# Eight small graphs per core: three products split into high and low parts, epsilon folded into the variance, the last bias on GpSimd, the last residual on TensorE, and a new order of calls

### Which function is being tuned?

```python
x: (64, 128, 256); adj: (64, 128, 128)          # adj is the adjacency of each graph
x = layernorm(x + L0(x, adj))    # Xw = x @ Wv + bv; e = leaky(sj + si + ab); alpha = adj * exp(e)
                                 # T = alpha / rowsum(alpha); relu(sum over k=0..2 of T^k x @ Wk[k] + bk[k])
x = layernorm(x + L1(x, adj))    # 8 heads of 32: Xp = x @ Wp + bp; Xc = Xp @ C^T
                                 # relu(tanh(adj * (Xc Xp^T)) Xp)
x = layernorm(x + L2(x, adj))    # q, k = split(x @ Wqk^T); w = softmax over rows(sum(qk^T/8 * adj)); w * (x @ Wv^T)
x = layernorm(x + L3(x, adj))    # relu(adj @ x @ W1 + b1); relu(adj @ x @ W2 + b2); adj @ x @ W3 + b3
# layernorm(x) = (x - mean) / sqrt(var + 1e-5) over the 256 features
```

### Which lines change?

The products with `W_P` (layer 1), `W_QKV` (layer 2) and `W_S1` (layer 3) are cut in two calls: the terms with the high part of the rows, which wait for that part alone, and the terms with the low part. Epsilon becomes a third group of statistics, with a count of 0 and a sum of squares of 256 times epsilon, which `bn_aggr` adds in; `norm_eps` is gone. The last bias comes by a broadcast load to all partitions, and GpSimd adds it to the residual (`c_x3b`); the 8 matmuls with `ones_r` that added it are gone. For the last lane TensorE also adds the residual, by a product with the identity in fp32, and VectorE reads the statistics and the rows from PSUM, without `c_sum`. All 22 warm-up products come first. The lists of calls of all engines are written in another order, which is shown only in part here.

```diff
+        stats = sb("stats", [P, LANES, 4, G, 9])
+        lanes = [Lane(n, ps, stats, sb) for n in range(LANES)]
...
+                for p0 in (0, DH):
+                    sp.dma_start(bias_raw[p0:p0 + 3, :], bk[:, 0:D]).then_inc(bias_loaded, 16)
+            def load_b3():
+                sp.dma_start(b3_rows[:], bk[0:1, D:2 * D].broadcast_to([P, D])).then_inc(b3_loaded, 16)
...
+            load_b3()
+            load_weights(4)
...
+            def high_rows(dst, hi, b, at, width, start):
+                for c in range(C):
+                    w_high, w_low = weights(at, width, c)
+                    pe.matmul(dst, hi[:, c, b, :], w_low, start=start and c == 0, stop=False, skip_group_check=True)
+                    pe.matmul(dst, hi[:, c, b, :], w_high, start=False, stop=False, skip_group_check=True)
+            def low_rows(dst, lo, b, at, width):
+                for c in range(C):
+                    mm = pe.matmul(dst, lo[:, c, b, :], weights(at, width, c)[0], start=False, stop=(c == C - 1),
+                                   skip_group_check=True)
+                return mm
...
-            def turned_times(t, bank, at, hi, lo, done):
+            def turned_high(t, bank, at, hi):
                 for m in range(C):
                     for c in range(C):
-                        mm = product(t.half(bank, m), weight_block(at, c, m), (hi[:, c], lo[:, c]),
-                                     m == 0 and c == 0, c == C - 1)
+                        w_high, w_low = weight_block(at, c, m)
+                        pe.matmul(t.half(bank, m), w_low, hi[:, c], start=(m == 0 and c == 0), stop=False,
+                                  skip_group_check=True)
+                        pe.matmul(t.half(bank, m), w_high, hi[:, c], start=False, stop=False, skip_group_check=True)
+            def turned_low(t, bank, at, lo, done):
+                for m in range(C):
+                    for c in range(C):
+                        mm = pe.matmul(t.half(bank, m), weight_block(at, c, m)[0], lo[:, c], start=False,
+                                       stop=(c == C - 1), skip_group_check=True)
                 mm.then_inc(done, 1)
...
             def a_xpt(t):
                 pe.wait_ge(x1_hi_ready, t.at(1))
+                turned_high(t, 0, W_P, t.x1_hi)
+            def a_xpt_lo(t):
                 pe.wait_ge(x1_lo_ready, t.at(1))
-                turned_times(t, 0, W_P, t.x1_hi, t.x1_lo, xpt_mm)
+                turned_low(t, 0, W_P, t.x1_lo, xpt_mm)
...
+                high_rows(t.bank(b)[:, 0:QKVW], t.x2_hi, b, W_QKV, QKVW, True)
+            def b_qkv_lo(t, b):
                 pe.wait_ge(x2_lo_ready, t.at(1))
-                mm = rows_times(t.bank(b)[:, 0:QKVW], t.x2_hi, t.x2_lo, b, W_QKV, QKVW, True, True)
+                mm = low_rows(t.bank(b)[:, 0:QKVW], t.x2_lo, b, W_QKV, QKVW)
...
+                turned_high(t, 1, W_S1, t.ax_hi)
+            def c_h1_lo(t):
                 pe.wait_ge(ax_lo_ready, t.at(1))
-                turned_times(t, 1, W_S1, t.ax_hi, t.ax_lo, h_pre_mm[1])
-            def high_rows(dst, hi, b, at, start):
-                for c in range(C):
-                    w_high, w_low = weights(at, D, c)
-                    pe.matmul(dst, hi[:, c, b, :], w_low, start=start and c == 0, stop=False, skip_group_check=True)
-                    pe.matmul(dst, hi[:, c, b, :], w_high, start=False, stop=False, skip_group_check=True)
-            def low_rows(dst, lo, b, at):
-                for c in range(C):
-                    mm = pe.matmul(dst, lo[:, c, b, :], weights(at, D, c)[0], start=False, stop=(c == C - 1),
-                                   skip_group_check=True)
-                return mm
+                turned_low(t, 1, W_S1, t.ax_lo, h_pre_mm[1])
...
-                pe.matmul(t.half(b, 0), ones_r[:], bias_rows[:, D:2 * D], start=True, stop=False,
-                          skip_group_check=True)
-                high_rows(t.half(b, 1), t.h2_hi, b, W_S3, False)
+                high_rows(t.half(b, 1), t.h2_hi, b, W_S3, D, True)
...
+            def c_x3b(t, b):
+                pe.wait_ge(x3b_ready, t.at(G, b + 1))
+                pe.matmul(t.half(b, 0), ident[:], t.yb[:, b, :], start=False, stop=False, skip_group_check=True)
             def c_out(t, b):
                 pe.wait_ge(s_ready[3], t.at(G, b + 1))
-                pe.matmul(t.half(b, 0), t.adj[:, b, :], t.s[:, b, :], start=False, stop=True,
+                pe.matmul(t.half(b, 0), t.adj[:, b, :], t.s[:, b, :], start=not t.last, stop=True,
                           skip_group_check=True).then_inc(o_mm, 1)
...
             warm(WARM[0])
+            warm(WARM[1])
+            warm(WARM[2])
             has_weights(0, 0)
             a_xw1(l0, 0, [0])
             a_xw1(l0, 1, [0])
-            warm(WARM[1])
             has_weights(0)
             a_xw1(l0, 0, [1])
             a_xw1(l0, 1, [1])
             start()
             start_bias()
-            warm(WARM[2])
...
             c_s3(l2, 0)
+            c_out(l1, 1)
+            c_s3(l2, 1)
             c_s3_lo(l2, 0)
-            c_s3(l2, 1)
             c_s3_lo(l2, 1)
+            c_s3(l3, 0)
             c_out(l2, 0)
-            c_s3(l3, 0)
+            c_x3b(l3, 0)
+            c_s3_lo(l3, 0)
             c_out(l2, 1)
-            c_s3_lo(l3, 0)
             c_s3(l3, 1)
+            c_x3b(l3, 1)
             c_s3_lo(l3, 1)
             c_out(l3, 0)
             c_out(l3, 1)
...
-            start()
+            xa_hi(l0, [0])
             split_weights(0, 0)
-            xa_hi(l0, [0])
+            split_weights(0, 1)
             xa_hi(l0, [1])
-            split_weights(0, 1)
             split_weights(1, 0)
             split_weights(1, 1)
+            split_weights(1, 2)
             xa_hi(l1)
...
             def norm_stats(n, t, graphs=range(G)):
                 y = (t.ya, t.ya, t.yb, t.yo)[n]
-                dve.wait_ge(y_ready[n], norm_step(n, t, graphs))
+                if n == 3 and t.last:
+                    y = t.ps
+                    dve.wait_ge(o_mm, t.at(G, graphs[-1] + 1))
+                else:
+                    dve.wait_ge(y_ready[n], norm_step(n, t, graphs))
                 for b in graphs:
-                    op = dve.bn_stats(t.st[n][:, b, :], y[:, b, :])
+                    op = dve.bn_stats(t.st[:, n, b, 0:6], y[:, b, 0:D])
                 op.then_inc(st_ready[n], 1)
             def norm_aggr(n, t, graphs=range(G)):
                 dve.wait_ge(st_ready[n], norm_step(n, t, graphs))
+                dve.wait_ge(eps_ready, 2)
                 for b in graphs:
-                    op = dve.bn_aggr(t.mv[n][:, b, :], t.st[n][:, b, :])
+                    op = dve.bn_aggr(t.mv[n][:, b, :], t.st[:, n, b, :])
                 op.then_inc(mv_ready[n], 1)
-            def norm_eps(n, t, graphs=range(G)):
-                part = slice(graphs[0], graphs[-1] + 1)
-                dve.wait_ge(mv_ready[n], norm_step(n, t, graphs))
-                dve.tensor_scalar(t.ve[n][:, part], t.mv[n][:, part, 1], EPS, None, ALU.add).then_inc(ve_ready[n], 1)
             def norm_rows(n, t, graphs=range(G)):
                 y, dst = ((t.ya, t.x1), (t.ya, t.x2), (t.yb, t.x3), (t.yo, t.x4))[n]
+                if n == 3 and t.last:
+                    y = t.ps
                 dve.wait_ge(rs_ready[n], norm_step(n, t, graphs))
                 for b in graphs:
-                    op = dve.tensor_scalar(dst[:, b, :], y[:, b, :], t.mv[n][:, b, 0:1],
+                    op = dve.tensor_scalar(dst[:, b, :], y[:, b, 0:D], t.mv[n][:, b, 0:1],
                                            t.rs[n][:, b:b + 1], ALU.subtract, ALU.mult)
                 op.then_inc(x_ready[n], 1)
...
             def c_sum(t, b):
-                dve.wait_ge(x_ready[2], t.at(1))
+                dve.wait_ge(x3b_ready, t.at(G, b + 1))
                 dve.wait_ge(o_mm, t.at(G, b + 1))
-                dve.tensor_tensor(t.yo[:, b, :], t.bank(b)[:, 0:D], t.x3[:, b, :], ALU.add).then_inc(y_ready[3], 1)
+                dve.tensor_tensor(t.yo[:, b, :], t.bank(b)[:, 0:D], t.yb[:, b, :], ALU.add).then_inc(y_ready[3], 1)
...
             norm_aggr(3, l1, [1])
-            norm_rows(3, l1, [0])
-            norm_eps(3, l1, [1])
-            c_h_lo(l3, 2)
-            c_sum(l2, 0)
-            norm_rows(3, l1, [1])
             norm_stats(3, l2, [0])
             c_sum(l2, 1)
             norm_aggr(3, l2, [0])
             norm_stats(3, l2, [1])
-            c_sum(l3, 0)
+            norm_rows(3, l1, [1])
             norm_aggr(3, l2, [1])
-            norm_eps(3, l2, [0])
+            norm_rows(3, l2, [0])
             norm_stats(3, l3, [0])
-            c_sum(l3, 1)
             norm_aggr(3, l3, [0])
-            norm_eps(3, l2, [1])
             norm_stats(3, l3, [1])
-            norm_eps(3, l3, [0])
             norm_aggr(3, l3, [1])
-            norm_rows(3, l2, [0])
-            norm_eps(3, l3, [1])
             norm_rows(3, l2, [1])
             norm_rows(3, l3, [0])
```

(149 more changed lines are left out.)

227 lines of the change are left out of this document (112 added, 115 removed).

### Where does the old version spend its time?

How to read it: one execution, slowest core, us unless ns; L and a number is a source line. 1 busy time by engine, 2 the same in 40 slices (tenths; PEclk the granted TensorE clock), 3 DMA queues, 4 the chain that set the end, 5 groups by cost and what they waited for, 6 DMA issues and landing times.

```text
span 117.4 us, 2488 instructions; the slowest of 8 cores (115.6 to 117.4 us)
## 1 busy us (share of the span) xinstructions
PE 107.3 (91%) x956; PEld 98.3 (84%) x956; DVE 81.8 (70%) x240; ACT 63.0 (54%) x142; POOL 17.9 (15%) x34
## 2 busy tenths in 40 slices
PE   5989999999999999998999987889999999999920
PEld 5989999999998988997778865688999999999700
DVE  0225334767969939964979689998797856349992
ACT  2626036332593845665385694286549586986400
POOL 6000700000210300010130002220202300005360
PEclk9999599999999999999999999999999999999995
DMA  2999999300000000000000000000000000000405
GB/s 64 200 268 317 281 287 224 125 0 0 3 6 0 0 0 6 0 3 6 0 0 0 0 6 0 0 0 8 0 0 0 0 6 0 0 0 0 149 30 179
DMA packets 5462, 6.35 MB, mean 54 GB/s; under 512 B 838, under 2 KB 4166, under 8 KB 5452
## 3 DMA queue, kind: packets, MB, share of 16 engines
q1 hardware_dynamic: 5020, 5.68, 16.4%
q10 hardware_dynamic: 432, 0.53, 2.2%
HBM read 5.16 MB, written 1.05 MB: 53 GB/s over the span
## 4 chain that ended last, share of the span: by engine, by line
PE 72%; DVE 12%; DMA 6%; ACT 3%; POOL 2%; issue 2%; ACTq 1%; POOLq 0%; DVEq 0%
PE ps L357 11%; PE ps L358 10%; PE ps L359 10%; DMA wv_cols<-in_wvT 6%; PE ps L387 6%; PE ps L523 4%; PE ps L458 3%; PE ps L480 3%; PE ps L588 3%; PE ps L593 3%; PE ps L589 3%; DVE st L1095 3%; PE ps L380 3%; POOL rs L1434 2%; PE ps L498 2%; DVE space L1117 2%
## 5 line engine op out<-in xcount | busy, mean ns | idle before, releaser
L1434 POOL TENSOR_TENSOR rs<-ve,neg_half 128x2 f32<-128x2 f32 (+1 forms) x20 | 14.0, 706 | 86.2 <-DVE ve L1110 86.2
L357 PE MATMUL ps<-w_hi,split 128*128 128x256 f32 (+2 forms) x64 | 20.9, 327 | 0.1
L358 PE MATMUL ps<-w_lo,split 128*128 128x256 f32 (+2 forms) x64 | 19.6, 306 | 0.0
L359 PE MATMUL ps<-w_hi,split 128*128 128x256 f32 (+2 forms) x64 | 19.4, 303 | 0.0
L864 ACT ACTIVATE space<-ps 128x512 f32<-128x512 f32 x20 | 11.5, 598 | 4.5 <-PE ps L458 2.0
L1117 DVE TENSOR_SCALAR space<-space,mv,rs 128x256 f32<-128x256 f32 x32 | 11.9, 407 | 2.7 <-POOL rs L1434 2.5
L357 PEld LDWEIGHTS ps<-w_hi,split 128*128 128x128 f32 x64 | 12.8, 200 | 0.5 <-issue 0.5
L358 PEld LDWEIGHTS ps<-w_lo,split 128*128 128x128 f32 x64 | 12.8, 200 | 0.2
L359 PEld LDWEIGHTS ps<-w_hi,split 128*128 128x128 f32 x64 | 12.8, 199 | 0.0
L1095 DVE BATCH_NORM_STATS2 st<-space 128x6 f32<-128x256 f32 x32 | 12.3, 416 | 0.2
L1199 DVE TENSOR_TENSOR space<-ps,space 128x1024 f32<-128x1024 f32 x8 | 9.6, 1220 | 2.2 <-PE ps L523 2.1
(11 more groups left out here) (94 smaller groups left out, 232.6 us busy)
## 6 DMA issues: line engine op xcount, KB each, us to landing
w_raw<-in_wraw SPq DMA_DIRECT2D x5, 256.0 KB, 7.2
space<-in_x SPq DMA_DIRECT2D x4, 256.0 KB, 6.3
out<-space SPq DMA_DIRECT2D x8, 128.0 KB, 1.8
space<-in_xT SPq DMA_DIRECT2D x3, 256.0 KB, 7.5
space<-in_aT SPq DMA_DIRECT2D x4, 128.0 KB, 7.1
w_raw<-in_wraw SPq DMA_DIRECT2D x1, 384.0 KB, 6.8
wv_cols<-in_wvT ACTq DMA_DIRECT2D x1, 262.5 KB, 7.3
w_raw<-in_wraw ACTq DMA_DIRECT2D x2, 128.0 KB, 3.9
```

The costliest lines, as they stand in the source:

```text
L357: pe.matmul(dst, left[1], right[0], start=start, stop=False, skip_group_check=True)
L358: pe.matmul(dst, left[0], right[1], start=False, stop=False, skip_group_check=True)
L359: return pe.matmul(dst, left[0], right[0], start=False, stop=stop, skip_group_check=True)
L1434: pool.tensor_tensor(t.rs[n][:, part], t.ve[n][:, part], neg_half[:, part], ALU.pow)\
```

### How long did it take before?

| | |
|---|---|
| time, median of 3 (lowest, highest) | 118.14 us (118.11, 118.97) |
| span of the profiled execution, slowest core (core 3) | 117.4 us |
| spans of the other seven cores | 115.6 to 116.1 us |
| mean granted clock: core 3, the others | 0.971; 0.989 to 0.997 |
| TensorE matmuls busy | 107.3 us (91%), 956 instructions |
| VectorE busy | 81.8 us (70%), 240 instructions |
| ScalarE busy | 63.0 us (54%), 142 instructions |
| GpSimd busy | 17.9 us (15%), 34 instructions |

### What was predicted before the run?

TensorE was taken to bound the kernel, with the chain over VectorE from 60 to 80 us and behind the last product. Minus 0.7, 1.1 and 0.8 us summed to 2.6 us, giving 115.5 us, range 113.6 to 117.8 us.

### What happened to the run time?

The kernel now needs 1.2% less time.

The median of 18 runs is 117.88 us (116.17 to 119.2), against 118.34 us (118.04 to 128.62) in 18 runs of the kernel before; the ratio is 0.988, with a 95% interval of 0.984 to 0.992.

The account below looks back on a forecast made before the run.

Parts of the forecast that it names:

- The step that failed: Start: with all warm-ups first, the first Wk product starts when its operands come, about 0.7 us sooner; minus 0.7 us.
- The clock: From 12 to 20 us: no gain kept for the granted clock of 0.81, a loss of about 1.5 us.
- The strongest way to the other side: Around 10 us TensorE idles, clock stays low longer, GpSimd's additions delay last norms: 119.5 us; slower by over 1%: 0.09.
- The middle: Middle: high terms stop waiting for low parts, twenty epsilon steps leave VectorE; half of 2.25 us idle, minus 1.1 us.
- TensorE's own work: On TensorE: eight bias products leave (1.0 us), two fp32 products come (0.4 to 0.9 us); no change.
- pair of c_out products: In the chain: such a pair took 0.43 us, so two more products cost 0.4 to 0.9 us.
- The end: Tail: last lane's c_sum (0.41 us) and an epsilon step (0.14 us) leave, VectorE's queue is shorter; minus 0.8 us.

### Why was the prediction wrong?

**The main cause.** The parts of the change won what they were to win, and one of its smallest pieces, putting all 22 warm-up products first, gave most of it back. With the warm-ups back between the first products the changed kernel took 116.35 us instead of 117.88, and no core in 32 was longer than 115.0 us, where in the changed kernel 30 of 144 were. With nothing but the bunched warm-ups the kernel before took 121.49 us instead of 118.28.

**The step that failed: with all warm-ups ahead of everything, "its operands set its start, and they come about 0.7 us sooner", minus 0.7 us for the first 128x258 product.** It assumed that warm-ups at the head of the list end before they are in the way. They run at the clock of the moment, and that rose between 4 and 5 us on one core and between 7 and 8 us on another, so they ended at 7.96 to 9.46 us; the first weight product, which started at 5.5 to 6.5 us before, now waited for them (7.7 to 9.2 us). The small products with `wv_cols`, on which the first 128x258 product depends, moved from 8.6 to 9.3 us to 9.2 to 10.7 us. Behind them nothing kept TensorE busy any more, and VectorE's last two subtractions of weights, for which it waits there, had moved to where GpSimd may be at work on the bias rows. Where the two met for longer than 0.1 us the pair took 1.02 and 1.04 us instead of 0.52 us and TensorE waited 0.85 us and more, and there the granted clock fell to 1.2 GHz (on the slowest core from 14.4 to 17.8 us). The first 128x258 product started at 10.96 to 12.98 us, against 11.24 to 11.91 us before. By the time it was not minus 0.7 but plus 1.5 us (117.88 against 116.35).

**The clock was left out of the sum, with the wrong reason.** The prediction saw that the slowest core before had lost some 1.5 us to a low clock from 12 to 20 us, kept nothing for it in the sum, and said that if this came on more cores nothing would be won there. That is what happened. The case was handled as luck, though the change removes the very work that fills TensorE at that place. The strongest way to the other side named it rightly (TensorE idle or nearly so around 10 us, the clock falling), but joined it with trouble on GpSimd and gave little weight to it. The eight additions on GpSimd did not hold up the norms: their tail is shorter than before. What GpSimd did lengthen was VectorE's pair of subtractions at the start. With eight cores and the slowest counted, a fall on 30 of 144 cores is a loss in 13 of 18 runs.

**The middle: minus 1.1 us, by half of TensorE's idle time.** Right in kind, and the parts won more than that. From the first 128x258 product to the last matmul a core of the kernel before took 98.95 us. With the split of the three products alone, in the old order, it took 98.0 us; with the epsilon steps alone left out 98.45 us; with the whole change and the last bias loaded behind the weights 97.3 to 97.5 us. That is 1.45 us from the two parts and 1.4 to 1.6 us from all, so if the parts add up, the new order of calls and the last bias on GpSimd add little of their own; neither was run alone. In the change as made the six cores that kept their clock took 97.5 to 98.7 us, a gain of 0.3 to 1.5 us: the broadcast load of the last bias stands ahead of the last weights, ScalarE waits for these, and TensorE up to 1.0 us for ScalarE. That loss was not foreseen.

**TensorE's own work: no change.** Nothing measured speaks against it. Busy time on the slowest core was 107.3 us before and 107.6 us after. The "pair of c_out products" of 0.43 us was misread: a `c_out` product is two records in the trace (16 for eight products), so 0.43 us is one product, and the two that come cost 0.86 us, the upper end of the 0.4 to 0.9 us, against some 1.0 us for the eight that leave.

**The end: minus 0.8 us.** Right in kind, a little small in size. The distance from the last matmul to VectorE's end fell from 2.90 to 1.97 us, 0.93 us, and the end of the last store behind it from 2.3 to 2.8 us to 2.2 to 2.3 us; with the last lane's sum back on VectorE the cores took 0.7 us more, and dropping the epsilon steps alone in the old kernel shortened the tail by 0.37 us.

**The sum.** Without the term at the start the forecast was minus 1.9 us, and with the warm-ups in place the cores went from 115.7 to 113.8 us, just that, but partly by luck: the middle and the end gave more than forecast, and the unforeseen wait behind the broadcast load took it back. The new order leans on the parts: joining the waits again in it cost 11.8 us of span (125.6 against 113.8), where the split in the old order is worth 0.9 us. With the bias loaded behind the weights, cores that keep their clock end 1.0 us sooner (113.0 against 114.0), of which the time, set by the slowest core, showed 0.35 us (117.53 against 117.88).

### What carries over to other kernels?

Warm-up work is worth what it does at the place where it stands: ahead of the first product it starts the clock, and between early products it keeps TensorE busy while operands arrive. Before moving it, look at how long TensorE would be nearly idle there on every core, and at what other engines do at the new moment to the work that it waits for, and add the risk of a fallen clock times the number of cores that have to escape it. Test a part alone in the old order, or undo it in the new one, but do not take the cost of an undo in a tuned order for the gain of the part.

### What did the runs show of the hardware beyond expectation?

- The clock rises at different moments on the cores of one execution. The same 44 warm-up passes took 6.61 us on core 2 and 8.11 us on core 7, and the page's clock row showed full speed all the while.
- A wait of 0.85 us, with 1.4 us of 128x2 products ahead of it and two bursts of full work around them, went with a fall of the granted clock. In the profiles of four kernels with bunched warm-ups (as changed, with the last bias loaded late, with the last sum on VectorE, and the kernel before with nothing else changed), all 12 cores that waited 0.85 to 2.17 us there fell, and all 20 that waited 0.35 to 0.52 us kept the clock through that stretch. Warm-ups between the products are no full guard: in the kernel before, core 3 fell at about 11.5 us, with a wait of 0.53 us ahead of the 128x2 products, while core 1, which waited 0.30 us, did not.
- The same two `w_lo` subtractions of VectorE took 0.52 us together, or up to 1.82 us while GpSimd worked on the bias rows. On the 32 cores of those four profiles the pair was longer than 0.52 us on ten, and on all ten it overlapped GpSimd's operations; on the other 22 it overlapped them by 0.1 us at most. On core 7 of the changed kernel the pair ended at 12.88 us and GpSimd at 12.86 us, on core 4 of the kernel before with bunched warm-ups at 12.91 and 12.88 us. No run moved GpSimd's operations to test it.
- A broadcast load of one 1 KB row to 128 partitions took 8.2 us to land, and the five 256 KB weight loads, most of them behind it, 8.9 us at the median on core 2 of the changed kernel, against 7.1 us on core 3 with the broadcast behind them. With the last sum back on VectorE, one core waited 1.79 us for work behind such weights and its granted clock fell there, at 28.3 us.
